# The place of the attention's value and sum products within a step of a merged attention and shared-expert loop

### What is the reference?

```python
xn = layernorm(x)                       # x: (8, 2048, 1024)
# attention: q, k, v through rank-32 products, 16 heads of 64
q, k, v = (split_heads(xn @ basis.T @ (amp * cos(phase)).T) for each of q, k, v)
out = softmax(q @ k.T * 64 ** -0.5) @ v
attn = out @ basis_o.T @ (amp_o * cos(phase_o)).T
# experts: 8 experts, top 2 of them per token, and a shared expert of width 2816
y = sum_e combine[t, e] * (silu(xn @ w_gate[e]) * (xn @ w_up[e])) @ w_down[e]
shared = (silu(xn @ sw_gate) * (xn @ sw_up)) @ sw_down
x = x + attn + y + shared
```

### What does the change do?

In each step of the merged loop TensorE's program has the values and sums of the step before directly behind the scores, ahead of the step's items. The other engines' programs are the same, and so are all matmuls.

```diff
             for st in range(NSTEP):
                 scores(st)
+                if st:
+                    values(st - 1)
                 for it in plan[st]:
                     item(it)
-                if st:
-                    values(st - 1)
             values(NSTEP - 1)
```

### Where does the old version spend its time?

The page is one execution under the profiler, slowest core; times in us unless marked ns, Lnnn a source line. Parts: engine busy times, 40 slices in busy tenths (PEclk is TensorE's granted clock), DMA queues, the critical chain, the costliest instruction groups (busy, mean ns, idle before and its releaser), DMA issues.

```text
span 1722.8 us, 31801 instructions; the slowest of 8 cores (1674.4 to 1722.8 us)
## 1 busy us (share of the span) xinstructions
PE 1432.1 (83%) x11870; PEld 760.7 (44%) x11962; DVE 610.1 (35%) x1106; ACT 872.2 (51%) x807; POOL 370.1 (21%) x317
## 2 busy tenths in 40 slices
PE   2464887777789999999989997999999999899854
PEld 1232222222223333333323346685867759577544
DVE  6644345445542212333322221232322223233344
ACT  2444775555577757776766704342423324243254
POOL 3452000000000000000130003334332334323344
PEclk9856898889899999999999999999999999999855
DMA  5462577655689212443423626899989889995300
GB/s 135 101 145 76 103 159 159 106 103 114 134 160 144 74 50 74 50 45 37 48 47 67 142 86 121 169 138 168 167 145 193 129 171 166 162 186 99 50 2 2
DMA packets 152659, 190.64 MB, mean 111 GB/s; under 512 B 27700, under 2 KB 121908, under 8 KB 150464
## 3 DMA queue, kind: packets, MB, share of 16 engines
q0 software_dynamic: 85632, 123.61, 46.4%
q1 hardware_dynamic: 58560, 63.97, 12.9%
q10 hardware_dynamic: 8320, 1.05, 0.4%
HBM read 270.04 MB, written 158.33 MB: 249 GB/s over the span
## 4 chain that ended last, share of the span: by engine, by line
PE 74%; DVE 11%; ACT 5%; issue 5%; DMA 1%; POOL 1%; another core or an unknown queue 1%; DVEq 0%; POOLq 0%; ACTq 0%; SPq 0%
PE p_f L1571 17%; PE p_sc L1704 13%; PE p_f L1600 9%; PE p_f L1733 6%; PE p_sc L1617 5%; PE p_pv L1631 4%; ACT Pt L1377 3%; PE p_pv L1704 3%; PE p_sm L1704 3%; PE p_f L1674 3%; PE p_sm L1635 3%; PE p_pv L1733 2%; PE p_sm L1733 2%; DVE sum_t L1253 2%; DVE hT L1285 1%
## 5 line engine op out<-in xcount | busy, mean ns | idle before, releaser
L1377 ACT ACTIVATE Pt<-p_sc,bias 128x2048 bf16<-128x2048 f32 x256 | 503.6, 1967 | 256.3 <-PE p_sc L1617 250.0
L1571 PE MATMUL p_f<-xnT,gring 128*128 128x512 bf16 x1408 | 359.2, 402 | 36.3 <-DVE accT L1054 23.2
L1571 PEld LDWEIGHTS p_f<-xnT,gring 128*128 128x128 bf16 x1408 | 129.7, 102 | 219.3 <-issue 104.1
L1285 DVE TENSOR_TENSOR hT<-sg,p_sc 128x512 bf16<-128x512 bf16 x152 | 104.6, 688 | 211.3 <-PE p_sc L1704 143.4
L598 POOL DMA_INDIRECT out<-y,idxG x80 | 125.3, 1567 | 218.9 <-ACT y L1411 189.4
L1600 PE MATMUL p_f<-Dw,hS 128*128 128x512 bf16 x704 | 166.3, 382 | 0.3
L1704 PE MATMUL p_sc<-xT,wG 128*128 128x0 bf16 x1216 | 140.0, 254 | 24.2 <-issue 9.9
L444 POOL DMA_DIRECT2D gring<-sw_gate x22 | 19.6, 892 | 622.1 <-PE p_f L1571 516.7
L1400 ACT ACTIVATE sg<-p_sc 128x512 bf16<-128x512 f32 x152 | 90.3, 597 | 111.2 <-PE p_sc L1704 71.0
L1704 PE MATMUL p_sc<-xT,wU 128*128 128x0 bf16 x1216 | 140.0, 253 | 7.0 <-issue 7.0
L547 POOL DMA_INDIRECT xg<-xn,idxG x80 | 81.0, 1012 | 293.8 <-PE p_f L1674 280.4
(11 more groups left out here) (269 smaller groups left out, 1565.9 us busy)
## 6 DMA issues: line engine op xcount, KB each, us to landing
wG<-w_gate POOLq DMA_DIRECT2D x8, 2816.0 KB
wU<-w_up POOLq DMA_DIRECT2D x8, 2816.0 KB
wD<-w_down POOLq DMA_DIRECT2D x8, 2816.0 KB
gring<-sw_gate POOLq DMA_DIRECT2D x22, 512.0 KB, 8.2
gring<-sw_up POOLq DMA_DIRECT2D x22, 512.0 KB, 11.5
kept_g<-zeros SPq DMA_DIRECT2D x4, 2816.0 KB, 12.7
kept_u<-zeros SPq DMA_DIRECT2D x4, 2816.0 KB, 12.2
kept_d<-zeros SPq DMA_DIRECT2D x4, 2816.0 KB, 16.2
```

What stands on the lines that cost most here:

```text
L1285: v.tensor_tensor(h_cols(hT, u, cf, blk), cols(u, sg[k % 2]), cols(u, p_gu[k % 3][1]), ALU.mult).then_inc(vec_done, 1)
L1377: s.activation(Pt[st % 2][:, :], p_sc[:, :], AF.Exp, scale=0.125, bias=bias[:]).then_inc(act_done, 1)
L1571: mm = t.matmul(p_f[m][:, :], gring[k % 3][:, w0:w0 + 128], xnT[:, kc * T + tg * 512: kc * T + tg * 512 + 512], start=(kc == 0), stop=(kc ...
```

### How fast was the old version?

| what | number |
|---|---|
| median of 3 runs | 1724.66 us (1719.96 to 1745.09) |
| profiled execution: its own time, span of its slowest core | 1724.39 us, 1722.8 us (core 1) |
| spans of the 8 cores | 1674.4 to 1722.8 us |
| TensorE (PE) busy | 1432.1 us, 83% |
| ScalarE (ACT) busy | 872.2 us, 51%, of it 256 exponentials of 1967 ns |
| VectorE (DVE) busy | 610.1 us, 35% |
| 450 to 700 us: PE busy, ACT busy, granted clock | 230.74 us, 174.85 us, 0.97 |
| PE's wait before the scores for the exponential | 44.5 us, 25 times |
| PE's wait before the values for the copy-out | 7.1 us, 3 times |
| PE's wait before the item R (rank-32 output) | 8.2 us, 3 times, for DVE's U |

### Faster or slower?

Run time went up by 0.64%.

| | before | changed |
|---|---|---|
| median | 1723.93 us, 20 runs | 1733.28 us, 20 runs |
| changed / before | | 1.0064, 95% interval 1.0044 to 1.0084 |
| profiled execution: own time, span of the slowest core | 1724.39, 1722.8 us | 1738.3, 1736.7 us |

What follows compares the result with a forecast made beforehand. TensorE was taken to bound the merged loop, barely ahead of the exponential's loop. 1724.7 us plus 21 (tanh) and net 25 (copy-out) gave 1771, set at 1767 us because some waits coincide; range 1743 to 1784.

Steps and rivals of the forecast that it cites:

- TensorE sets the pace by a hair: Merged loop: a one-item step takes TensorE 2.70 us, the loop from scores through exponential to next scores 2.68 us.
- The copy-out's new wait: Merged loop, 15 times: values wait for VectorE's evacuation and two copies, 2.1 us, 2.9 behind a G; some 30 us.
- What that wait gives back: Merged loop: three R items, which waited 8.2 us for the same VectorE chain, give about 5 us back.
- The late tanh: Merged loop: a G's tanh on ScalarE delays the next exponential by 0.3 us, for some 70 G items: 21 us.
- The way to the other side: Merged loop: tanh fits or is absorbed, copy-outs overlap exponential-bound steps; some 15 us remain, 1740 us; within 2%: 0.27.

Runs made afterwards that it cites:

- the four test kernels: Against the kernel before: all but opening values moved, 1.0014; opening values alone moved, 0.9999; reciprocal replaced by a product, old order 0.9795, new order 1.0030.

### Why was the prediction wrong?

**The outcome and its main cause.** The kernel became 0.64% slower (1.0044 to 1.0084), about 11 us, where 43 us were forecast. The direction was right. In the merged loop the opening values, which need VectorE's copy of the finished sums, now meet that copy with no item in between: TensorE's wait for it went from 7.1 to 37.5 us. But TensorE waited less, by 22.5 us, for VectorE at other places, mostly a step or two later, because that wait held it back until VectorE was nearly through its queue. The tanh, now ahead of the exponential on ScalarE, delayed 54 steps and added about 6 us. The loop grew by 15.3 us on core 5, where the forecast has 46 us (21 for the tanh, 25 for the copy-out). Two terms make up the difference: some 18 us of waits given back that it did not count, and 15 us too much for the tanh.

**TensorE sets the pace by a hair: right.** A step with one item takes 2.70 us, and the chain from the scores through the exponential to the next scores 2.68; behind a G, 0.15 us of delay of the exponential came out as 0.12 us of step.

**The copy-out's new wait: right in size, in part by luck.** It is the wait of the values that open a group of 16 steps for VectorE's copies of the finished sums. Some 30 us were forecast for 15 places: 2.9 us behind a G, 2.1 us behind another item that VectorE must evacuate, 1.4 behind a D that needs no evacuation, none in an empty step. Measured: 30.4 us more wait on core 5, 2.0 us at most places behind a U item and 1.4 behind such a D. Misses cancel in the sum: the empty step waited 1.6 us; the four places behind a G waited 2.3, 0.4, 6.1 and 2.4 us more than before, and at the one with 6.1 us 4.2 us of wait for the routing went away in the same step. With the opening values alone moved, the wait rose by 24.9 us.

**What that wait gives back: this step failed.** The prediction let only the three R items (rank-32 output), which had waited 8.2 us for VectorE's product U, give back, 5 us in sum. That term was right: they wait 3.3 us for it now. But it treated the new waits as added to a loop that otherwise ran on, and put every other wait that TensorE already had for VectorE's queue at no change. Of these, 17.6 us went away: 7.4 of G and U items for silu_t and hS, 7.4 behind the routing's accT, 1.4 of one-hot products, 1.4 of an R item for hS. By place: TensorE's waits grew by 26.1 us in the 15 opening steps and shrank by 18.0 us in the two steps behind each. The reason is VectorE's order. After the two copies come the reciprocal (3.35 us) and a product (0.69), and the evacuations of the next items queue behind them. In the old order TensorE ran past the copies and met this queue two steps later, where it stood 1.16 us at one such place. In the new order it first stands 1.96 us there at the copies, and two steps later it has no wait. The experiment that tells this apart took the reciprocal away in both orders (0.43 us in its place, the division left out): the old order's loop lost 25 us, the new order's nothing, and the change between them cost 41.4 us instead of 15.3. TensorE's waits in the opening steps grew by the same 26.1 us, but those in the two steps behind each shrank by 0.2 us instead of 18.0. The missed term is what the old order itself waited for the long chain; the forecast subtracted it only where the trace named U as the releaser.

The Trainium skill, "VectorE: DVE Perf Modes", section "First, the fixed hardware budget", says that the reciprocal is made by iterative divide steps repeated 8 times. In the trace it is the long instruction of the chain: 3352 ns against 692 for the copy that fills the same 128x512 tile from PSUM. How many steps it takes inside, no run here shows.

**The late tanh: the mechanism right, the size off.** A G item's tanh now stands ahead of the next exponential. The forecast was 0.3 us for each of 70 G items, 21 us. The trace shows 0.12 us in 54 steps, 6.3 us; this term was 15 us too high. The tanh is ready 0.22 us behind the scores' start, as assumed (0.25). But the exponential starts 0.49 us behind the tanh's start, not 0.60 us: the two overlap by 0.11 us, where the sum had them end to end. So the exponential is 0.15 us late, and the 0.02 to 0.03 us by which the step was longer than the exponential's loop take a little of that. With the opening values left in the old place and all others moved, the loop grew by 10.7 us on core 5 (9.3 on cores 4 to 7). 57 steps with a delay of this kind make 7.1 us of it, and 1.6 us are items that ran at the lower granted clock.

The Trainium skill, "ScalarE: Activation LUTs", section "What ACT_TABLE_LOAD costs", says that back-to-back activations overlap by about 93 ns. The trace agrees: 0.11 us here.

**The way to the other side.** The prediction named it: the tanh fits or is absorbed, and the copy-outs overlap with steps bound by the exponential, which leaves 15 us and 1740 us. The loop did grow by 15 us, but for another reason: the tanh does not fit, its delay is only shorter, and the copy-outs were paid in full at their place and saved later, as waits on VectorE and not on the exponential (TensorE's waits for the exponential went from 38.9 to 40.1 us).

**What stays open.** The loop grew by 14.7 us on cores 4 to 7, the time by 11 (7.6 to 14.5 by its interval). From the last scores to the end, the mean of cores 4 to 7 was 699.2 us before and 691.2 after, in one profiled execution each. In the four test kernels it was 687.2 to 692.0, in the old order as in the new. So the profile of the kernel before has the long tail, and no run here gives the difference a cause. The granted clock has a part in the lengths of single steps. In 4 of the 15 opening steps it was 1.00 before and 0.52 to 0.76 with the change, and there an item took 3.0 to 3.6 us instead of 1.9; elsewhere in the loop such items became fewer, so that their number did not grow (19 before, 18 with the change). That the new wait brings the lower clock on is not shown. Moving the copy-out ahead of the items' evacuations was not tried.

### What carries over to other kernels?

A new wait at an engine's queue is not simply added: before counting it, follow the bottleneck engine for the next steps and take off every wait on the same queue that it already has there. Here 22.5 of 30.4 us came back, 74%. The same view shows what a hidden cost is worth: with the reciprocal cut from 3.35 to 0.43 us the old order's loop lost 25 us (19 of it waits) and the new order's nothing, though it had been as long in both. And where two instructions of one engine stand end to end in the sum, take the distance of their starts from a place in the trace where they run back to back, not the first one's duration.

### What did the runs show of the hardware that was not expected?

- On ScalarE a tanh of 128x512 from PSUM, shown as 0.60 us, lets an exponential start 0.49 us after its own start (745.89 and 746.38).
- The reciprocal of a 128x512 float32 tile on VectorE took 3352 ns, a product with a constant on the same tile 427 ns, a factor of 7.9.
- The order of values (128x32 weights), scores (32x128 weights) and full 128x128 items showed no cost by itself: of the 56 steps with one D item outside the group openings, 51 took 2.67 to 2.71 us in the old order and 54 in the new.
